# A decoder layer on one core: norm roots on GpSimd, memory transposes ahead of scores, places in a cross tile's list

## The chip, the cores and the metric

The kernel runs on one core of one Trainium2 chip. Its engines are TensorE (PE; its weight loads are listed as PEld), VectorE (DVE), ScalarE (ACT), GpSimd (POOL) and SyncE (SP), each with a queue of its own that it works off in order. The metric is the device time of the program in microseconds; the kernel before took 1657.33 us, the median of three runs (1655.93 to 1659.48).

## The reference

One decoder layer on x of 4 x 1024 tokens, 256 wide, each of three parts followed by a layer norm of its sum with its input:

```
x = layernorm(x + attn(x))        # (x - mean) / sqrt(var + 1e-5)
x = layernorm(x + xattn(x, ctx))
x = layernorm(x + ffn(x))
```

- attn: x times rsqrt(mean(x*x) + eps) times a gain; q, k, v of 16 heads of 64; rotary positions on q and k; attention inside segments of 128 tokens, causal, with 16 memory keys and values a head put in front; an output projection.
- xattn: 16 heads of 16, keys and values from 77 context rows a batch, an output projection, biases.
- ffn: 8 experts, two a token by a softmax router, silu(gate) * up, down, and a shared expert with a sigmoid gate.

So each token row has four roots: one for the mean square of x and three for variances.

## The kernel before

The 4096 tokens are 32 segments of 128 (`SEGS`) and 8 tiles of 512 (`TILES`, four segments each). The program has two blocks. The first, `self_attention`, does attention for all segments and the cross attention and router of tiles 0 to 6; the second, `experts`, does the cross attention of tile 7, the experts, and the last norm.

**The order is written out.** `segment_steps` turns the string `ORDER` into steps for one segment s: `p` (projection chunk, of segment s+1), `r` (transposes of rotated q and k, of s+1), `s` (scores, with the exponential and its row sums on ACT), `n` (normalise on POOL), `t` (transposes of probabilities), `m` (transposes of the memory probabilities), `a` (probabilities times values), `y` (output projection), `x` (transposes of x, of s+2), `g` (rope tables times the root). A capital letter is the segment before: `T3 s1 M1` is the last transposes of segment s-1's probabilities, the second scores of s, the second memory transposes of s-1, and `A0` its values. One list is made for all engines, and each engine goes through it and does what is its own in a step, so a step's place in the list is its place in every queue. Waits between engines are semaphores.

**Two lists are mixed.** `LAYER` is the list of one cross tile; its dots are places for other work. `mixed` spreads the four segments' own steps evenly over the dots, in order. Steps of a cross tile: `n1s`, `n1a` (statistics and sums of the first norm, DVE), `n1r` (its root), `n1n` (scaling and shift, ACT), `tx`, `cq`, `cs` (transposes, queries, scores), `ce` (exponential on ACT, behind a subtraction on POOL), `ca`, `cw` (transposes of probabilities, values), `to`, `co` (output), then `n2s`, `n2a`, `n2r`, `n2n` for the second norm, `t2` and the router. Even tiles have the steps of `CONTEXT` ahead of these. In the second block the same list of tile 7 is mixed with the work of the experts.

**The roots before.** `rsqrt_steps` (L324 to L333) computes 1/sqrt on DVE from an integer shift and subtraction and three rounds of Newton's step, 12 instructions on 128x4 numbers, each waiting for the one before it. For the mean square of x one more instruction takes out the scale (L1197); for a layer norm one more makes the shift (L359). The root of a cross tile's norm is cut into three parts with dots between them (`n1r0 . n1r1 . n1r2`), that of x into three steps `sr` put among the steps of a segment. The final norm's step `fr` does its three parts at once.

**What the other steps of the prediction touch.** `s` writes one score tile of two banks for four heads; the ring of it has one slot. DVE reduces it (L1234), ACT takes four exponentials (L1354), DVE makes the reciprocal (L1241), POOL multiplies (L1052, L1054). Copies of transposes from PSUM are ACT's: probabilities L1365, memory probabilities L1361. The memory part of `a` is L1144, the rest L1153. POOL adds the two halves of a rotation (L1043) which PE then transposes (L1108). L590 transposes the scaled first norm, L618 the cross probabilities, L366 is the norms' scaling on ACT. In the experts L1568 is the shared expert's down product and L1645 the low half of its hidden values; L1531 and L1518 are POOL's indirect DMAs, gathers and scatters.

Of the kernel before, what the change touches and what calls it, by code (L numbers as in the profile page):

```python
# [8 lines left out]
I32 = mybir.dt.int32  # L9
ALU = mybir.AluOpType  # L10
# [3 lines left out]
P = 128  # L14
D = 256
# [29 lines left out]
MAGIC = float(0x5F3759DF)  # L45
PASSES = [(0, 0), (0, 1), (1, 0)]
W_SCALE, X_SCALE, H_SCALE = 64.0, 64.0, 32.0
QKV_X, QKV_W, OUT_X, OUT_W = 16.0, 64.0, 16.0, 64.0

# [81 lines left out]
def attention_steps():  # L131

    work = [("load", 0), ("ss", 0, 0), ("ss", 0, 1), ("ss", 0, 2), ("ss", 0, 3)]
    for step in segment_steps(-1):
        work += [("sr", 0, 0), ("sr", 0, 1), ("sr", 0, 2), step] if step[0] == "gain" else [step]
# [116 lines left out]
RSQRT_STEPS = 12  # L252
# [5 lines left out]
def numbered(steps, uses):  # L258

    first, n = {}, 0  # L260
    for step in steps:
        if step[0] in uses:
# [10 lines left out]
FINAL = {step[1:]: n + RSQRT_STEPS + 1 for step, n in numbered(EXPERTS, {"add": 1, "fs": 2 * NB, "fr": RSQRT_STEPS + 1}).items()  # L273
         if step[0] == "fr"}
# [43 lines left out]
LN_STEPS = 2 * NB + RSQRT_STEPS + 1  # L318
ROUTER_STEPS = 20
PLACE_STEPS = 1 + GB + 15  # L320


def rsqrt_steps(dve, chain, out, var, eps, tmp_a, tmp_b, part=None):

    if part in (None, 0):
        chain.then(dve.tensor_scalar(tmp_a, var, eps, None, ALU.add))
        chain.then(dve.tensor_scalar(tmp_b.bitcast(I32), tmp_a.bitcast(I32), 1, None, ALU.logical_shift_right))
        chain.then(dve.tensor_scalar(out.bitcast(I32), tmp_b.bitcast(I32), -1.0, MAGIC, ALU.mult, ALU.add))
    for n in range(3):
        if part in (None, n):  # L330
            chain.then(dve.tensor_tensor(tmp_b, out, out, ALU.mult))
            chain.then(dve.scalar_tensor_tensor(out=tmp_b, in0=tmp_b, scalar=-0.5, in1=tmp_a, op0=ALU.mult, op1=ALU.mult))
            chain.then(dve.scalar_tensor_tensor(out=out, in0=tmp_b, scalar=1.5, in1=out, op0=ALU.add, op1=ALU.mult))  # L333
# [19 lines left out]
def norm_root(dve, chain, buffers, part):  # L353
    _, ag, rstd, ta, tb, shift = buffers
    if part == 0:
        dve.wait_ge(chain.sem, chain.at)
    rsqrt_steps(dve, chain, rstd[:, :], ag[:, :, 1], LN_EPS, ta[:, :], tb[:, :], part)
    if part == 2:
        chain.then(dve.scalar_tensor_tensor(out=shift[:, :], in0=ag[:, :, 0], scalar=-1.0, in1=rstd[:, :], op0=ALU.mult, op1=ALU.mult))  # L359


def norm_scale(act, buffers, src, dst, signal):

    _, _, rstd, _, _, shift = buffers
# [47 lines left out]
class Cross:  # L412


    def __init__(self, nc, ctx, dram):
# [3 lines left out]
        def sem(name):  # L419
# [10 lines left out]
            ("stats", [P, NB, 6]), ("mean_var", [P, NB, 2]), ("rstd", [P, NB]), ("tmp_a", [P, NB]), ("tmp_b", [P, NB]),  # L430
            ("shift", [P, NB]))]
        self.x1T = self.oxT = self.x2T = sb("x1_transposed", [P, KD, TT])
# [35 lines left out]
        self.s_chain = sem("attention_chain")  # L468
# [58 lines left out]
def cross_pool(pool, c, step):  # L527
# [3 lines left out]
    rw = c.rw  # L531
    if kind == "tx" and step[2] == KD - 1:
# [146 lines left out]
def cross_vector(dve, c, step, chain, route):  # L679
# [35 lines left out]
    if kind == "n1r" or kind == "n2r":  # L715
        norm_root(dve, chain, c.ln, step[2])
# [112 lines left out]
def cross_scalar(act, c, step):  # L829
# [11 lines left out]
    if kind == "n1n":  # L841
        y1 = c.xy[:, T % 3, :, :]
        act.wait_ge(c.s_chain, (2 * T + 1) * LN_STEPS)
        norm_scale(act, c.ln, y1, y1, c.s_x1)
    if kind == "n2n":
        act.wait_ge(c.s_chain, (2 * T + 2) * LN_STEPS)
# [39 lines left out]
def self_attention(nc, c):  # L886
# [6 lines left out]
    with ExitStack() as ctx:  # L893
# [24 lines left out]
        tmp_a = sb("rms_tmp_a", [P, NB])  # L918
        tmp_b = sb("rms_tmp_b", [P, NB])
# [37 lines left out]
        s_rms = sem("rms_chain")  # L957
# [71 lines left out]
        def _(pool):  # L1029
            pool.memset(zero[:, :], 0.0).then_inc(s_static, 1)  # L1030
# [7 lines left out]
            for step in ATTENTION:  # L1038
# [9 lines left out]
                elif kind == "n":  # L1048
# [6 lines left out]
                                       ).then_inc(s_pm, 1)  # L1055
                elif kind == "wc":
# [110 lines left out]
        def _(dve):  # L1167
            rms, chain, route, places = Chain(s_rms, dve), Chain(c.s_chain, dve), Chain(c.s_route, dve), Chain(c.s_place, dve)
# [3 lines left out]
            for step in ATTENTION:  # L1172
# [11 lines left out]
                if kind == "gain":  # L1184
                    n = step[1]
                    if n % NB == 0:
                        dve.wait_ge(rope_in[n // NB % 2], (n // NB // 2 + 1) * 16)
                    dve.tensor_scalar(rope_r[:, n % 2, :, :], rope[:, n // NB % 2, n % NB, :, :], rstd[:, n:n + 1], None, ALU.mult
                                      ).then_inc(s_rope, 1)
                if kind == "sr":  # L1190
                    T, part = step[1:]
                    own = slice(T * NB, T * NB + NB)
                    if part == 0:
                        dve.wait_ge(s_sq, (T + 1) * NB)
                    rsqrt_steps(dve, rms, rstd[:, own], ms[:, own], RMS_EPS, tmp_a[:, :], tmp_b[:, :], part)
                if kind == "sr" and step[2] == 2:
# [644 lines left out]
```

## Time and profile before

| | |
|---|---|
| median of three runs | 1657.33 us |
| the profiled execution | 1659.04 us |
| its span, first to last instruction | 1656.8 us |
| mean granted TensorE clock | 0.946 |
| PE busy | 1417.0 us, 86% |
| DVE busy | 916.3 us, 55% |
| ACT busy | 835.6 us, 50% |
| POOL busy | 612.3 us, 37% |

The page shows one execution. A busy time is a sum over an engine's instructions; waits are not in it, and matmuls are pipelined, so a busy PE is not PE at its peak. A wait is put down to the instruction that came last by the profile. The granted clock is the share of full speed that TensorE was given. A line with a leading time is from the timeline, in order of time; there the number in brackets is how long the engine stood idle before the instruction and what ended that.

### The profile page before, as it was taken

What the parts mean: (1) busy time and instruction counts of PE and PEld (TensorE: products, weight loads), DVE (VectorE), ACT (ScalarE), POOL (GpSimd) and SP (SyncE); (2) the same over time, 40 slices, a digit from 0 to 9 for tenths busy, and PEclk for the clock granted to TensorE, in tenths of its full rate; (3) what the DMA queues carried; (4) which work ended last, traced back from release to release, by engine and by line L of the source; (5) the groups of instructions that cost most, each with busy time, mean ns of one, the idle gap of its engine ahead of it and who ended that gap; (6) DMA issues with size and microseconds to landing.
All of it is one profiled execution on the core that took longest, in us unless ns stands there. A gap on an engine that the chain in (4) does not pass through costs nothing. (4 is left out here: it accounts for less than half of the span.)

```text
span 1656.8 us, 30152 instructions
## 1 busy us (share of the span) xinstructions
PE 1417.0 (86%) x10360; PEld 1006.9 (61%) x10360; DVE 916.3 (55%) x2391; ACT 835.6 (50%) x2367; POOL 612.3 (37%) x631
## 2 busy tenths in 40 slices
PE   3889988799998879979897899898778899999975
PEld 1556566567656656756565576566346577767643
DVE  5554564664656466466646565653343544566465
ACT  4546555555655555555445556455234444444422
POOL 1444443344444334433434444342342051221070
PEclk9999999899999989999999899898889999999988
DMA  6080101000110100011001001000841353344241
GB/s 193 2 275 20 38 20 49 33 21 19 64 38 20 50 32 21 20 64 39 13 26 63 19 21 47 19 11 27 304 178 48 105 198 100 115 145 137 90 137 42
DMA packets 101537, 118.60 MB, mean 72 GB/s; under 512 B 17943, under 2 KB 90180, under 8 KB 101393
## 3 DMA queue, kind: packets, MB, share of 16 engines
q1 hardware_dynamic: 81376, 75.80, 14.2%
q10 hardware_dynamic: 13872, 24.09, 4.4%
q0 software_dynamic: 6144, 16.79, 3.1%
q8 instruction: 91, 1.49, 0.4%
q14 instruction: 54, 0.43, 0.1%
HBM read 64.61 MB, written 52.04 MB: 70 GB/s over the span
## 5 line engine op out<-in xcount | busy, mean ns | idle before, releaser
L1354 ACT ACTIVATE probs<-ps_s,score_bias 128x144 f32<-128x144 f32 x512 | 187.6, 378 | 232.2 <-DVE score_bias L1234 232.1
L1102 PE MATMUL ps_work<-w_qkv_split,x_transposed_split 128*128 128x512 f16 x1152 | 287.3, 390 | 14.8 <-DVE x_transposed_split L1215 8.7
L1043 POOL TENSOR_TENSOR roped<-rot_cos,rot_sin 128x512 f32<-128x512 f32 x128 | 163.7, 1280 | 235.0 <-DVE rot_sin L1230 234.9
L1102 PEld LDWEIGHTS ps_work<-w_qkv_split,x_transposed_split 128*128 128x128 f16 x1152 | 112.3, 101 | 132.5 <-issue 34.5
L1052 POOL TENSOR_TENSOR probs<-probs,sum_reciprocal 128x512 f32<-128x512 f32 x128 | 137.7, 1076 | 138.1 <-DVE sum_reciprocal L1241 138.1
L1227 DVE TENSOR_TENSOR rot_cos<-ps_work,rope_scaled 128x512 f32<-128x512 f32 x128 | 87.7, 685 | 85.9 <-PE ps_work L1102 85.3
L1531 POOL DMA_INDIRECT x_scores<-values_by_expert,pair_place x64 | 61.9, 968 | 178.4 <-DMA values_by_expert<-pairs_out 127.3
L1234 DVE TENSOR_REDUCE score_bias<-ps_s 128x4 f32<-128x576 f32 x128 | 96.3, 752 | 54.5 <-PE ps_s L1124 53.3
L542 POOL TENSOR_TENSOR x_scores<-x_scores,x_max 128x1232 f32<-128x1232 f32 x32 | 72.3, 2260 | 144.1 <-DVE x_max L729 144.1
L1631 DVE SCALAR_TENSOR_TENSOR silu_gate<-ps_m,silu_gate 128x352 f32<-128x352 f32 (+2 forms) x102 | 57.2, 561 | 120.6 <-PE ps_m L1595 65.0
L1720 ACT ACTIVATE silu_gate<-ps_m 128x352 f32<-128x352 f32 (+2 forms) x102 | 50.3, 493 | 108.6 <-PE ps_m L1558 68.8
L1354 ACT ACTIVATION_READ_ACCUMULATOR probs<-ps_s,score_bias 128x1 f32 x512 | 103.9, 203 | 0.0
L1246 DVE SCALAR_TENSOR_TENSOR ads_out_transposed_split<-ps_work,ads_out_transposed_split 128x512 f16<-128x512 f32 x64 | 43.8, 690 | 108.1 <-ACT ads_out_transposed_split L1370 107.8
L1124 PE MATMUL ps_s<-k_transposed,q_transposed 64*128 64x144 f32 x1024 | 100.2, 315 | 0.0
L1365 ACT COPY probs_transposed<-ps_work 128x512 f32<-128x512 f32 x128 | 76.4, 597 | 42.1 <-PE ps_work L1130 39.4
L1614 PE MATMUL ps_m<-w_down_split,x_then_y 128*128 (+1 forms) x702 | 90.6, 274 | 7.7 <-DVE pairs_transposed_split L1664 6.4
L1162 PE MATMUL ps_work<-w_out_split,ads_out_transposed_split 128*128 128x256 f16 x768 | 94.2, 273 | 2.5 <-ACT x_probs_transposed L867 1.9
L1058 POOL TENSOR_TENSOR expert_weights_split<-expert_weights,expert_weights_split 128x768 f16<-128x768 f32 x27 | 44.4, 1645 | 138.2 <-ACT expert_weights L1330 138.2
L1595 PE MATMUL ps_m<-w_gate_split,pairs_transposed_split 128*128 x468 | 83.6, 315 | 9.2 <-ACT pairs_out L1759 7.5
L1124 PEld LDWEIGHTS ps_s<-k_transposed,q_transposed 64*128 64x128 f32 x1024 | 72.1, 191 | 31.3 <-issue 31.3
L1162 PEld LDWEIGHTS ps_work<-w_out_split,ads_out_transposed_split 128*128 128x128 f16 x768 | 74.5, 98 | 24.1 <-issue 3.9
L1144 PE MATMUL ps_work<-mem_probs_transposed,mem_v_blocks 64*128 64x128 f32 x512 | 46.1, 330 | 49.9 <-ACT mem_probs_transposed L1361 47.2
(230 smaller groups left out, 3131.4 us busy)
## 6 DMA issues: line engine op xcount, KB each, us to landing
expert_split<-expert_weights_split ACTq DMA_DIRECT2D x27, 384.0 KB, 2.6
tokens_by_expert<-zero_rows SPq DMA_DIRECT2D x2, 4992.0 KB, 25.2
x_then_y<-tokens_by_expert SPq DMA_DIRECT2D x78, 128.0 KB
values_by_expert<-pairs_out SPq DMA_DIRECT2D x78, 128.0 KB
x_then_y<-in_x SPq DMA_DIRECT2D x8, 512.0 KB, 4.4
x_rows<-x_heads_then_x SPq DMA_DIRECT2D x8, 512.0 KB, 4.9
x_split_rows<-x_transposed_split SPq DMA_DIRECT2D x8, 512.0 KB, 2.7
x_split_loaded<-x_split_rows SPq DMA_DIRECT2D x8, 512.0 KB, 6.4
```

What stands on the lines that cost most here:

```text
L542: pool.tensor_tensor(x, x, bcast(c.mx[:, t % 2, :].rearrange("p (g h) -> p g h", g=KD), 3, NCTX), ALU.subtract).then_inc(c.s_sub, 1)
L1043: pool.tensor_tensor(roped[:, k, :, :].rearrange("p h (s j) -> p s h j", s=2), rot_a[:, k % 2, :].rearrange("p (s h j) -> p s h j", s=2, h=8),
L1052: pool.tensor_tensor(prob[:, heads, 0:SEG], prob[:, heads, 0:SEG], bcast(rc[:, heads], 2, SEG), ALU.mult).then_inc(s_norm, 1)
L1102: ins = pe.matmul(at, xT[:, s % 2, zx, h, :], wqkv[:, zw, h, ch * 512:(ch + 1) * 512], start=(h == 0 and z == 0), stop=(h == KD - 1 and z ...
L1124: ins = pe.matmul(ps_s[:, z, p * NK:(p + 1) * NK], qT[half, cur, 2 * k + p, :], kt[half, cur, 2 * k + p, :], start=False, stop=(p == 1))
L1162: ins = pe.matmul(at[:, 0:D], oT[:, zo, 4 * k + j, :], wo[:, zw, 4 * (j // 2) + 2 * k + j % 2, :], start=(j == 0 and z == 0), stop=(j == 3 ...
L1227: dve.tensor_tensor(rot_a[:, k % 2, :].rearrange("p (q j) -> p q j", q=16), at.rearrange("p (q j) -> p q j", q=16), bcast(cos, 1, 16), ALU ...
L1234: dve.tensor_reduce(nm[:, 4 * k:4 * k + 4].rearrange("p (h z) -> p z h", z=2), ps_s[:, :, 0:2 * NK].rearrange("p z (h k) -> p z h k", h=2) ...
L1354: ins = act.activation(prob[:, 4 * k + h, :], ps_s[:, h % 2, (h // 2) * NK:(h // 2 + 1) * NK], ACT.Exp, bias=nm[:, 4 * k + h:4 * k + h + 1 ...
L1365: act.copy(pT[:, 4 * k:4 * k + 4, :], at.rearrange("p (h t) -> p h t", h=4)).then_inc(drained, 1)
L1595: ins = pe.matmul(ps_m[:, u % 4, 0:I], xq[:, q % 2, zx, k, :], w_e, start=(k == 0 and p == 0), stop=(k == KD - 1 and p == 2))
L1614: ins = pe.matmul(at[:, 0:D], hQ[0:m, q % 2, zh, n * P:(n + 1) * P], w_t, start=(n == 0 and p == 0), stop=(n == len(IT) - 1 and p == 2))
```

## The change

- The integer start and Newton's rounds are gone. A layer norm's root is four instructions on POOL: add of eps, power -0.5, product with the mean, product with -1, each waiting for the one before. That of x's mean square is two, add and power; the scale is now in ACT's square. A tile of -0.5 is set by POOL at the start.
- A root is one step: `n1r` and `n2r` instead of three each, `sr` one instead of three, behind the ninth step of a segment. POOL waits for DVE's sums, ACT's scaling waits for POOL, DVE's rope scaling waits for POOL.
- In `ORDER`, `M1` stands ahead of `s1`.
- `LAYER` has 75 dots before and after. Two are added between `cs11` and `ca00`, one between the first root and `n1n`, one behind `n1n`; the two dots between the parts of each root are gone.

```diff
-ORDER = "g0 T2 s0 p0 n0 p1 T3 s1 M1 p2 r0 n1 A0 s2 t0 r1 p3 Y0 n2 t1 m0 s3 r2 p4 Y1 x0 n3 p5 x1 r3".split()
+ORDER = "g0 T2 s0 p0 n0 p1 T3 M1 s1 p2 r0 n1 A0 s2 t0 r1 p3 Y0 n2 t1 m0 s3 r2 p4 Y1 x0 n3 p5 x1 r3".split()
...
-LAYER = (". . n1s0 . n1s1 . n1a . n1r0 . n1r1 . n1r2 . n1n . . . tx0 . tx1 . . cq0 . cq1 . . cs00 . . cs01 . . cs10 . . ce0 cs11 . . "
+LAYER = (". . n1s0 . n1s1 . n1a . n1r . . n1n . . . . tx0 . tx1 . . cq0 . cq1 . . cs00 . . cs01 . . cs10 . . ce0 cs11 . . . . "
          "ca00 . ca01 . ca02 . ce1 cs20 . cw0 . cs21 . . ca10 . ca11 . ca12 . ce2 cs30 . cw1 . cs31 . . "
-         "ca20 . ca21 . ca22 . ce3 . cw2 . ca30 . ca31 . ca32 . . cw3 . . to0 . to1 . . co0 . co1 . n2s0 . n2s1 . n2a . n2r0 . n2r1 . n2r2 . n2n . . . . "
+         "ca20 . ca21 . ca22 . ce3 . cw2 . ca30 . ca31 . ca32 . . cw3 . . to0 . to1 . . co0 . co1 . n2s0 . n2s1 . n2a . n2r . n2n . . . . "
...
             if b == 2:
-                steps = steps[:6] + [("sr", T + 1, 0)] + steps[6:11] + [("sr", T + 1, 1)] + steps[11:16] + [("sr", T + 1, 2)] + steps[16:]
+                steps = steps[:9] + [("sr", T + 1)] + steps[9:]
...
+def norm_root(pool, buffers, half, s_root, n):
+    _, ag, rstd, shift = buffers
+    pool.tensor_scalar(rstd[:, :], ag[:, :, 1], LN_EPS, None, ALU.add).then_inc(s_root, 1)
+    pool.wait_ge(s_root, ROOT_STEPS * n + 1)
+    pool.tensor_tensor(rstd[:, :], rstd[:, :], half[:, :], ALU.pow).then_inc(s_root, 1)
+    pool.wait_ge(s_root, ROOT_STEPS * n + 2)
+    pool.tensor_tensor(shift[:, :], ag[:, :, 0], rstd[:, :], ALU.mult).then_inc(s_root, 1)
+    pool.wait_ge(s_root, ROOT_STEPS * n + 3)
+    pool.tensor_scalar(shift[:, :], shift[:, :], -1.0, None, ALU.mult).then_inc(s_root, 1)
...
@@ cross_pool
+    if kind == "n1r" or kind == "n2r":
+        n = 2 * T + (kind == "n2r")
+        pool.wait_ge(c.s_chain, (n + 1) * LN_STEPS)
+        norm_root(pool, c.ln, c.half, c.s_root, n)
...
@@ block.gpsimd of self_attention
+                elif kind == "sr":
+                    T = step[1]
+                    own = slice(T * NB, T * NB + NB)
+                    pool.wait_ge(s_half, 1)
+                    pool.wait_ge(s_sq, (T + 1) * NB)
+                    pool.tensor_scalar(rstd[:, own], ms[:, own], RMS_EPS * RMS_SCALE ** 2, None, ALU.add).then_inc(s_rms, 1)
+                    pool.wait_ge(s_rms, 2 * T + 1)
+                    pool.tensor_tensor(rstd[:, own], rstd[:, own], c.half[:, :], ALU.pow).then_inc(s_rms, 1)
...
@@ block.gpsimd of experts
+                if kind == "fr":
+                    g, h = step[1:]
+                    pool.wait_ge(s_final, FINAL[g, h])
+                    norm_root(pool, ln_final, c.half, s_froot, g * GT + h)
...
@@ ACT, first norm's scaling (the second and the last alike)
-        act.wait_ge(c.s_chain, (2 * T + 1) * LN_STEPS)
+        act.wait_ge(c.s_root, ROOT_STEPS * (2 * T + 1))
```

## Rows read from the trace of the kernel before

**Rows 1.** The page: busy us (share) and instructions of each engine.

```profile
PE 1417.0 (86%) x10360; PEld 1006.9 (61%) x10360; DVE 916.3 (55%) x2391; ACT 835.6 (50%) x2367; POOL 612.3 (37%) x631
```

**Rows 2.** Busy time by stretch: length, engines, PEclk, DMA share, GB/s.

```profile
42.00:1158.00 1116.00, 981.98 (x7432) 702.58 (x7434) 638.90 (x1661) 616.10 (x1894) 463.92 (x478) 0.95 0.12 40
```

**Rows 3.** Waits of PE: tile, line, releaser, us in all, times, longest.

```profile
PE ps_work L1144 <- ACT mem_probs_transposed L1361: 47.2, 14, 7.9
PE ps_m L1568 <- DVE hidden_shared L1645: 22.6, 6, 6.1
PE ps_work L618 <- ACT x_scores L862: 14.6, 4, 5.1
PE ps_work L590 <- ACT x_then_y L366: 10.8, 10, 5.0
PE ps_s L1120 <- ACT probs L1354: 10.7, 10, 1.9
PE ps_work L1144 <- DVE rot_sin L1230: 2.6, 2, 1.4
```

**Rows 4.** Timeline of PE at L1144: start, us, instructions, [idle <-releaser].

```profile
322.53 2.08 PE L1144 MATMUL ps_work<-mem_probs_transposed,mem_v_blocks 64*128 64x128 f32 x16 [7.87 <-ACT mem_probs_transposed L1361]
287.40 1.16 PE L1144 MATMUL ps_work<-mem_probs_transposed,mem_v_blocks 64*128 64x128 f32 x16 [3.63 <-ACT mem_probs_transposed L1361]
464.58 1.16 PE L1144 MATMUL ps_work<-mem_probs_transposed,mem_v_blocks 64*128 64x128 f32 x16 [1.42 <-ACT mem_probs_transposed L1361]
```

**Rows 5.** Timeline of all engines, 308 to 323 us, an odd tile's first norm.

```profile
308.82 0.38 DVE L350 BATCH_NORM_AGGREGATE ln_mean_var<-ln_stats 128x2 f32<-128x6 f32 x4
311.22 0.22 ACT L1354 ACTIVATION_READ_ACCUMULATOR probs<-ps_s,score_bias 128x1 f32 x1
312.38 1.26 POOL L1043 TENSOR_TENSOR roped<-rot_cos,rot_sin 128x512 f32<-128x512 f32 x1 [4.43 <-DVE rot_sin L1230]
312.47 1.19 DVE L332 SCALAR_TENSOR_TENSOR ln_tmp_b<-ln_tmp_b,ln_tmp_a 128x4 f32<-128x4 f32 x1
314.06 0.60 PE L1108 MATMUL ps_work<-identity,roped 128*128 128x128 f32 x4
317.83 0.76 DVE L1234 TENSOR_REDUCE score_bias<-ps_s 128x4 f32<-128x576 f32 x1
318.62 0.38 ACT L1354 ACTIVATE probs<-ps_s,score_bias 128x144 f32<-128x144 f32 x1 [6.26 <-DVE score_bias L1234]
320.06 2.07 ACT L366 ACTIVATE x_then_y<-x_then_y,ln_shift,ln_rstd 128x256 f32<-128x256 f32 x4
322.02 0.26 ACT L1361 COPY mem_probs_transposed<-ps_work 128x128 f32<-128x128 f32 x1
```

**Rows 6.** DVE instructions with ln_tmp_b, rms_tmp_b, ln_final_tmp_b, by stretch.

```profile
0.00:1657.00 1657.00, 44.72 (x176) 0.95 0.22 72
0.00:1657.00 1657.00, 32.68 (x88) 0.95 0.22 72
0.00:1657.00 1657.00, 14.42 (x88) 0.95 0.22 72
```

**Rows 7.** POOL groups: line, operation, count | busy us, mean ns | idle.

```profile
L542 POOL TENSOR_TENSOR x_scores<-x_scores,x_max 128x1232 f32<-128x1232 f32 x32 | 72.3, 2260 | 144.1 <-DVE x_max L729 144.1
L1054 POOL TENSOR_TENSOR mem_probs<-probs,sum_reciprocal 128x64 f32<-128x64 f32 x128 | 37.5, 293 | 0.0
L1034 POOL MEMSET chosen_before<- 128x8 f32 x1 | 0.1, 99 | 0.0
```

**Rows 8.** Timeline of DVE at the start of the kernel.

```profile
16.74 0.16 DVE L326 TENSOR_SCALAR rms_tmp_a<-mean_square 128x4 f32<-128x4 f32 x1
19.31 0.27 DVE L1188 TENSOR_SCALAR rope_scaled<-rope_tile,rms_reciprocal 128x96 f32<-128x96 f32 x1
```

**Rows 9.** Timeline of the last norm, DVE and ACT.

```profile
1648.87 0.17 DVE L326 TENSOR_SCALAR ln_final_tmp_a<-ln_final_mean_var 128x4 f32<-128x4 f32 x1
1651.45 2.07 ACT L366 ACTIVATE out_tile<-acc,ln_final_shift,ln_final_rstd 128x256 f32<-128x256 f32 x4 [10.60 <-DVE ln_final_shift L359]
```

More of the change, by code:

```diff
@@ L134, in attention_steps @@
     for step in segment_steps(-1):
-        work += [("sr", 0, 0), ("sr", 0, 1), ("sr", 0, 2), step] if step[0] == "gain" else [step]
+        work += [("sr", 0), step] if step[0] == "gain" else [step]
     own = []
@@ L272 @@
 LO = numbered(EXPERTS, {"hi": 1})
-FINAL = {step[1:]: n + RSQRT_STEPS + 1 for step, n in numbered(EXPERTS, {"add": 1, "fs": 2 * NB, "fr": RSQRT_STEPS + 1}).items()
-         if step[0] == "fr"}
+FINAL = {step[1:]: n for step, n in numbered(EXPERTS, {"add": 1, "fs": 2 * NB, "fr": 0}).items() if step[0] == "fr"}
 SIL = 3
@@ L315, in then @@
         self.eng.wait_ge(self.sem, self.at)
-LN_STEPS = 2 * NB + RSQRT_STEPS + 1
+LN_STEPS, ROOT_STEPS = 2 * NB, 4
 ROUTER_STEPS = 20
 PLACE_STEPS = 1 + GB + 15
[L323 to L333, printed above, removed]
 def norm_stats(dve, chain, buffers, src, blocks):
@@ L350, in norm_sums @@
         dve.bn_aggr(ag[:, t, :], st[:, t, :]).then_inc(chain.sem, 1)
[L353 to L359, printed above, removed]
+def norm_root(pool, buffers, half, s_root, n):
[7 more added lines that the diff above has]
+    pool.tensor_scalar(shift[:, :], shift[:, :], -1.0, None, ALU.mult).then_inc(s_root, 1)
 def norm_scale(act, buffers, src, dst, signal):
-    _, _, rstd, _, _, shift = buffers
+    _, _, rstd, shift = buffers
     for t in range(NB):
@@ L429, in __init__ @@
         self.ln = [sb(f"ln_{part}", shape) for part, shape in (
-            ("stats", [P, NB, 6]), ("mean_var", [P, NB, 2]), ("rstd", [P, NB]), ("tmp_a", [P, NB]), ("tmp_b", [P, NB]),
+            ("stats", [P, NB, 6]), ("mean_var", [P, NB, 2]), ("rstd", [P, NB]),
             ("shift", [P, NB]))]
+        self.half = sb("minus_half", [P, NB])
         self.x1T = self.oxT = self.x2T = sb("x1_transposed", [P, KD, TT])
@@ L714, in cross_vector @@
         norm_sums(dve, chain, c.ln, c.s_step)
-    if kind == "n1r" or kind == "n2r":
-        norm_root(dve, chain, c.ln, step[2])
     if kind == "cs":
@@ L956, in self_attention @@
         s_sq = sem("squares_ready")
-        s_rms = sem("rms_chain")
+        s_rms = sem("rms_root_ready")
+        s_half = sem("half_ready")
         s_rope = sem("rope_scaled_ready")
@@ L1029, in _ @@
         def _(pool):
+            pool.memset(c.half[:, :], -0.5).then_inc(s_half, 1)
             pool.memset(zero[:, :], 0.0).then_inc(s_static, 1)
@@ L1167, in _ @@
         def _(dve):
-            rms, chain, route, places = Chain(s_rms, dve), Chain(c.s_chain, dve), Chain(c.s_route, dve), Chain(c.s_place, dve)
+            chain, route, places = Chain(c.s_chain, dve), Chain(c.s_route, dve), Chain(c.s_place, dve)
             dve.wait_ge(s_g, 16)
@@ L1186, in _ @@
                     if n % NB == 0:
+                        dve.wait_ge(s_rms, 2 * (n // NB + 1))
+                    if n % NB == 0:
                         dve.wait_ge(rope_in[n // NB % 2], (n // NB // 2 + 1) * 16)
@@ L1189, in _ @@
                                       ).then_inc(s_rope, 1)
[L1190 to L1196, printed above, removed]
-                    rms.then(dve.tensor_scalar(rstd[:, own], rstd[:, own], 1.0 / (QKV_X * QKV_W), None, ALU.mult))
                 if kind == "w":
@@ L1317, in _ @@
                         act.wait_ge(s_sq, n)
-                    act.activation(square[:, :], c.xy[:, T % 3, b, :], ACT.Square, scale=float(D) ** -0.5,
+                    act.activation(square[:, :], c.xy[:, T % 3, b, :], ACT.Square, scale=RMS_SCALE * float(D) ** -0.5,
                                    accum_out=ms[:, n:n + 1]).then_inc(s_sq, 1)
@@ L1699, in _ @@
                     norm_sums(dve, final, ln_final, s_step)
-                if kind == "fr":
-                    for part in range(3):
-                        norm_root(dve, final, ln_final, part)
         @block.scalar
```

15 lines of the change are left out of this document (7 added, 8 removed).

## The prediction

> **What bounds the kernel now.** I read the page's head first. TensorE (PE) is busy 86% of the span, the next engine 55% [rows 1]. The work falls in two blocks: attention with the cross attention mixed in, to 1158 us, and the experts from 1166 us. In the first, PE is idle 134 of 1116 us and runs at a mean granted clock of 0.95, while DVE, ACT and POOL are busy 639, 616 and 464 us [rows 2]. So PE sets the time, and what can be won is what its queue waits for. PE's waits [rows 3] name few places. First stands L1144, the memory matmuls of step `a`: 47.2 us in 14 waits for ACT's copy of the transposed memory probabilities (L1361), and 2.6 us for DVE. Then L618, the cross transposes, 14.6 us behind the exponential of the cross scores; L590, the transposes of the first norm's result, 10.8 us; L1568, in the experts, 22.6 us behind DVE (L1645).
>
> The timeline around PE's waits shows L1144's as a few long ones [rows 4]. Three of the kind of 7.87 us (the others 7.88 and 7.32) stand at the first norm of an odd tile; four stand at the second norm of an even tile (3.63; the others 3.01, 5.33 and 2.54); nine smaller ones share the other 12.2 us of 49.8. The three long ones have one story [rows 5]. DVE has the means and variances by 309.2 us. It then works through the 13 root instructions, in three parts between its other steps, to 317.8; the middle part holds one of 1.19 us, where the undisturbed ones take 0.16 [rows 6], because POOL's L1043 (1.26 us) runs beside it. Only then comes the reduction for second scores (317.83). ACT, in order, waits 6.26 us for that, does four exponentials, then the norm's four scalings (2.07 us), and only then the 0.26 us copy, which ends at 322.3. PE had long made the transposes, and was through with what is ahead of step `a` at 314.66 (L1108's end).
>
> **The parts of the change.** *Memory transposes ahead of second scores.* On ACT the copy now stands behind the copy of the last probabilities and ahead of the second exponentials. In the case of [rows 5]: the root moves to POOL, the norm's scalings now stand ahead of the probabilities' copy; they can start when the first exponentials are through (311.4) and the root is there. 311.4 + 2.07 + 0.6 + 0.26 = 314.4, and PE comes at 314.66. So 7.9 goes to about nothing; the three give 22 of 23.1 us. At the second norm ACT's order changes alike, but with the norm's scalings and the transposes of x2 nearer: I take 11 of 14.5. Of the nine small ones, some wait for a free bank, which a swap doesn't give: 6 of 12.2. Together 39. What is late next is the score ring: it has one slot, so the third scores wait for the second exponentials, which now end later by the two copies ahead (0.9 us); PE has step `a` (1.16 us for its memory part at full clock [rows 4], the rest behind it) to spend before it asks, which covers them. Nothing is added on PE.
>
> *Roots by POOL.* DVE loses 13 instructions for each of 32 roots (8 for x, 16 in the cross layer, 8 final). Those that touch the second temporary alone, 11 of 13, are 44.7, 32.7 and 14.4 us [rows 6], some 92 us, of which at 0.164 us each, the mean of the final group's 88 (14.42 / 88), only 58 would be there: 34 us is the blocking by POOL. POOL gains 4 instructions for each of 24 and 2 for each of 8, 112 in all. The nearest rows are the 128x64 product, 293 ns, and the 128x8 memset, 99 ns [rows 7]: I take 0.2 us for add and products with 0.1 us between dependent ones. The power isn't in the trace: bounded by 0.1 us (memset) below and 2.3 us (the widest product, [rows 7]) above. I take 0.5 us, nearer to the 0.29 us of the small product since four elements a partition are little work in any loop. A root is then 0.2 + 0.5 + 0.2 + 0.2 + 0.3 = 1.4 us; 32 are some 40 us, 30 of them in block one where POOL has 652 us idle. Behind it in POOL's queue stand the rotation's sums and the normalised probabilities; whoever needs them (the transposes L1108 and L1130) comes some microseconds later, as L1108 at 314.06 for a sum that ended before [rows 5]. The new wait of POOL for DVE's sums holds nothing up: its next work comes from later steps of DVE's queue.
>
> [rows 5] show a 128x4 DVE instruction stretched to the length of the POOL instruction beside it. The Trainium skill (SBUF — State Buffer, Who interferes with whom) has it that the pair of ports that DVE shares with GpSimd is locked for a whole instruction, and goes to whoever started first. It speaks against the change as well: a long power would keep DVE's two-input work out for its length; by it the sum is as below if the power is short, and is the slower rival's if it is long.
>
> *At the start*, DVE's root stands between its first weight split and the rope scaling, from 16.74 to 19.31 us [rows 8], and the weight splits behind it pace PE. POOL, idle then, can do it while DVE splits the first weights: a gain of 2 us (bounds 0 and 2.6). The Trainium skill (GPSIMD Engine Reference, Instruction dispatch) gives about 6 us for the first call of a freshly loaded function; by that the first root ends no earlier than DVE's did, the 2 us are not won, and the sum is higher by 2 to 3. No row here shows it.
>
> *Four more places.* The list of a cross tile has 75 dots before and after: two more between the last scores of the second block and the first cross transposes, one more on either side of the first norm's scaling, and four fewer around the removed parts of the roots (two net from the second norm). A dot is worth some 1.7 steps of attention. In even tiles a step `a` and scores now come between ce0 and ca00, over 5 us of PE work, so the waits of up to 5.1 us at L618 go: 12 of 14.6 us. The scaling ahead of L590 has its root 3 us or more sooner: 6 of 10.8. The second norm loses places that its shorter root no longer needs.
>
> *Experts.* In the tail each of the last four norms has its 13 DVE instructions in 2.58 us (1648.87 to 1651.45, [rows 9]). Three stand ahead of the subtraction L1645 for which PE waits up to 6.1 us [rows 3]: 3 x 2.5 = 7.5. The last goes from 2.6 to 1.4: 1.2. I take off 1 for the gathers behind the root in POOL's queue: 8. In the first group's loop four roots leave DVE (10.4 us at most); PE is near full there, I take 3.
>
> **The sum.** Waits of PE in block one: 39 + 12 + 6 = 57. Not all reaches the end, as the other 50 or so us of its waits there (for exponentials, copies of keys, cross copies) are of the same make and grow when PE comes sooner: bounds 15 and 57, I take 60%, 34. Clock: after a long wait PE runs at half level: 16 matmuls of L1144 take 2.08 us there, 1.16 at the upper level [rows 4]. A mean of 0.95 is 0.05 x 2 x 1116 = 112 us at the lower level; were half of it gone, PE would be 28 us shorter at most. I take 7. Start 2, experts 11. 34 + 7 + 2 + 11 = 54. The profiled execution took 1659.0 us (span 1656.8): 1605. The median shown is 1657.3, 1.7 below, so 1604.
>
> **Rivals.** *The waits move.* A wait at L1144 is replaced by one at the next scores (one slot, L1120) or by the transposes of the rotated tiles behind a POOL that does 1.4 us more. For it: L1120 already waits 10.7 us for the exponentials [rows 3]. Against: the arithmetic of [rows 5] leaves 5 us there. Then 15 of 57 come through, nothing from the clock, 9 of the experts: 25, 1633. The same time would come from a power of 2 us.
> *All of it comes through*, as PE is the bound and three other engines have slack: 57 + 15 for the clock + 2 + 11 = 85, 1573. Against: such chains are seldom so kind.
> *The change doesn't do what it says*: DVE's relief is hidden in block one and only the tail speaks: 9, 1648.
> *Slower: the power is slow.* One mechanism: POOL's queue, at the root. Each root then delays the scaling on ACT, with the copies queued behind it, and POOL's rotation sums. In [rows 5] POOL's root may end 311.4 against a start of 309.3, so up to a power of about 1.5 us it is free; beyond it, each of 32 roots costs the excess. 54 / 32 = 1.7, so from a power of 3.2 us the gain is eaten. At 4 us: 32 x 2.5 = 80, less 54: 26 slower, 1683. For it: an operation unlike all others here. Against: no POOL instruction in the trace is as long, at 300 times the elements.
>
> **How the numbers follow.** Forecast (1590 to 1620) 50%; the waits move (to 1643) 24%; all comes through 13%; only the tail 6%; slow power 7%. What can be told from no change is 0.2%, 3.3 us. Faster: 50 + 24 + 13 and most of the tail's 6, less a little for error, 91%; same 2%; slower 7%. The range leaves out the tail case and the slow power above, and part of the best below: 1576 to 1643.
>
> **What would show it.** In the profile after: L1144's wait for L1361 under 12 us and no piece of 7 us; L618's under 4; DVE some 100 us less busy; a POOL root of 1.4 us from add to last product; out_tile's scaling within 2 us of the last sums; a clock over 0.95. The forecast is wrong if L1120, L1108 or L1130 take up what L1144 loses, or if the power's row is over 1.5 us.

## The result and the profile after

The changed kernel takes 1558.63 us (median of four runs, 1557.80 to 1560.06) against 1656.63 us of the kernel before, run beside it: ratio 0.9409 [0.9392, 0.9426], 98 us less. The forecast was 1604 us, the range 1576 to 1643. It is faster, as forecast, but by nearly twice as much, and outside the range.

The profiled execution took 1560.06 us (span 1558.0). Its head, the line that answers to [rows 1]:

```profile
PE 1392.3 (89%) x10360; PEld 984.7 (63%) x10360; DVE 819.3 (53%) x1975; ACT 829.3 (53%) x2365; POOL 666.2 (43%) x744
```

DVE has lost 416 instructions and 97 us, POOL has gained 113 instructions and 54 us, and PE is busy 25 us less with the same instructions.

The stretches of the span tell where the time went. Both traces are divided where the second block starts (POOL's memset of silu_gate), at the routed experts' first product, at the second round of gathers and at the end. The columns are: stretch, length, busy us and instructions of PE, PEld, DVE, ACT and POOL, granted clock, DMA share, GB/s. The kernel before:

```profile
0.00:1165.00 1165.00, 1003.00 (x7534) 713.48 (x7534) 664.59 (x1719) 633.94 (x1928) 471.76 (x492) 0.95 0.14 45
1165.00:1269.00 104.00, 77.85 (x440) 47.76 (x440) 41.76 (x89) 39.52 (x59) 45.61 (x41) 0.85 0.59 207
1269.00:1574.00 305.00, 284.04 (x2115) 214.54 (x2116) 158.66 (x429) 141.00 (x342) 63.29 (x66) 0.99 0.39 122
1574.00:1657.00 83.00, 52.10 (x273) 31.15 (x271) 51.28 (x156) 21.14 (x39) 31.59 (x32) 0.84 0.29 89
```

The kernel after:

```profile
0.00:1063.60 1063.60, 981.41 (x7534) 692.06 (x7534) 588.34 (x1433) 630.02 (x1928) 506.89 (x565) 0.97 0.15 49
1063.60:1171.00 107.40, 74.59 (x438) 47.11 (x439) 39.88 (x75) 35.57 (x54) 46.08 (x45) 0.87 0.60 202
1171.00:1479.00 308.00, 285.35 (x2121) 215.93 (x2120) 148.90 (x364) 142.57 (x345) 72.32 (x87) 0.99 0.39 121
1479.00:1558.00 79.00, 50.95 (x271) 29.56 (x268) 42.18 (x103) 21.13 (x39) 40.87 (x48) 0.83 0.30 94
```

Block one is 101.4 us shorter. PE's busy time in it fell by 21.6 us, its idle time (length less busy) from 162.0 to 82.2, by 79.8. Block two as a whole gave nothing: its last stretch is 4 us shorter, its first two are 3.4 and 3 longer.

Some of PE's waits in block one after (tile, line, releaser, us in all, times, longest; L583 and L1143 are the L590 and L1144 of [rows 3]):

```profile
PE ps_s L1119 <- ACT k_transposed L1337: 8.6, 12, 1.2
PE ps_s L1119 <- ACT probs L1347: 8.1, 10, 1.5
PE ps_work L583 <- ACT x_then_y L353: 6.0, 8, 3.4
PE ps_work L623 <- ACT x_probs_transposed L858: 3.2, 3, 1.5
PE ps_work L583 <- ACT k_transposed L1337: 2.1, 2, 1.1
PE ps_work L1143 <- ACT mem_probs_transposed L1354: 1.1, 1, 1.1
```

At L1143, 49.8 us of waits have become 1.1. Those at the cross transposes (14.6) are gone, those at the first norm's transposes went from 10.8 to 6.0, with 2.1 for copies of keys. Most other waits did not grow, as I had thought; they fell. One did grow: the transposes of the second norm's result wait 4.2 us for its scaling, 0.8 before. Three of before that [rows 3] does not hold:

```profile
PE ps_work L630 <- ACT x_probs_transposed L867: 8.5, 9, 1.8
PE ps_work L630 <- DVE x_scores L723: 6.1, 2, 3.1
PE ps_work L1108 <- ACT q_transposed L1348: 4.4, 5, 2.1
```

L630, the cross values, was 14.6 and is 3.2 (L623 after); L1108 was 4.4 and is 1.1.

ACT's largest wait in block one, in total, is that of the exponentials for DVE's reduction of the scores (`score_bias`), which stood behind pieces of the roots in DVE's queue. Before and after:

```profile
ACT probs L1354 <- DVE score_bias L1234: 232.1, 119, 6.3
ACT probs L1347 <- DVE score_bias L1227: 184.2, 114, 5.0
```

It fell by 48 us. The experiments come back to it.

The timeline of an odd tile's first norm, which answers to [rows 5], after (start, us, engine, instruction):

```profile
286.40 0.38 DVE L335 BATCH_NORM_AGGREGATE ln_mean_var<-ln_stats 128x2 f32<-128x6 f32 x4
286.87 0.23 POOL L340 TENSOR_SCALAR ln_rstd<-ln_mean_var 128x4 f32<-128x4 f32 x1 [1.34 <-DVE ln_mean_var L335]
287.18 1.04 POOL L342 TENSOR_TENSOR ln_rstd<-ln_rstd,minus_half 128x4 f32<-128x4 f32 x1
288.29 0.20 POOL L344 TENSOR_TENSOR ln_shift<-ln_mean_var,ln_rstd 128x4 f32<-128x4 f32 x1
288.58 0.24 POOL L346 TENSOR_SCALAR ln_shift<-ln_shift 128x4 f32<-128x4 f32 x1
288.89 2.07 ACT L353 ACTIVATE x_then_y<-x_then_y,ln_shift,ln_rstd 128x256 f32<-128x256 f32 x4
291.46 0.27 ACT L1354 COPY mem_probs_transposed<-ps_work 128x128 f32<-128x128 f32 x1
293.75 1.16 PE L1143 MATMUL ps_work<-mem_probs_transposed,mem_v_blocks 64*128 64x128 f32 x16
```

POOL, idle 1.34 us, starts 0.09 us behind DVE's sums. The root takes 1.95 us, the scaling starts 2.1 us after the sums, and the copy ends 2.0 us ahead of the product that had waited for it for 7.87 us. That product takes 1.16 us, not 2.08.

### The profile page after: what moved, and what is told of

Same layout as the page of the kernel before. It is cut to its first block and busy times, and to the rows that moved or that the text cites. A ratio compares the mean times of both kernels' runs of the same rounds, so it can differ in the third digit from the quotient of the medians.

```text
span 1558.0 us, 29815 instructions
## 1 busy us (share of the span) xinstructions
PE 1392.3 (89%) x10360; PEld 984.7 (63%) x10360; DVE 819.3 (53%) x1975; ACT 829.3 (53%) x2365; POOL 666.2 (43%) x744
## 5 line engine op out<-in xcount | busy, mean ns | idle before, releaser
L1347 ACT ACTIVATE probs<-ps_s,score_bias 128x144 f32<-128x144 f32 x512 | 187.6, 379 | 184.3 <-DVE score_bias L1227 184.2
L1101 PEld LDWEIGHTS ps_work<-w_qkv_split,x_transposed_split 128*128 128x128 f16 x1152 | 110.7, 101 | 137.4 <-issue 37.3
L1161 PE MATMUL ps_work<-w_out_split,ads_out_transposed_split 128*128 128x256 f16 x768 | 97.7, 279 | 0.7 <-DVE ads_out_transposed_split L1239 0.7
L1516 POOL DMA_INDIRECT tokens_by_expert<-x_to_scatter,pair_place x64 | 62.9, 983 | 63.3 <-DVE tile_expert L816 31.9
L1593 PE MATMUL ps_m<-w_up_split,pairs_transposed_split 128*128 x468 | 83.7, 315 | 1.8 <-DVE x_then_y L1671 1.8
```

The costliest lines, as they stand in the source:

```text
L1101: ins = pe.matmul(at, xT[:, s % 2, zx, h, :], wqkv[:, zw, h, ch * 512:(ch + 1) * 512], start=(h == 0 and z == 0), stop=(h == KD - 1 and z ...
L1161: ins = pe.matmul(at[:, 0:D], oT[:, zo, 4 * k + j, :], wo[:, zw, 4 * (j // 2) + 2 * k + j % 2, :], start=(j == 0 and z == 0), stop=(j == 3 ...
L1347: ins = act.activation(prob[:, 4 * k + h, :], ps_s[:, h % 2, (h // 2) * NK:(h // 2 + 1) * NK], ACT.Exp, bias=nm[:, 4 * k + h:4 * k + h + 1 ...
L1516: pool.indirect_dma_start(pairs_dram[g], bass.IndirectOffsetOnAxis(ap=c.idx[:, g, z, b:b + 1], axis=0), x2g[:, j % 2, t, :], None).then_in ...
L1593: ins = pe.matmul(ps_m[:, u % 4, 0:I], xq[:, q % 2, zx, k, :], w_e, start=(k == 0 and p == 0), stop=(k == KD - 1 and p == 2))
```

## The experiments

The change has three parts: S, the swap of `M1` and `s1`; R, all roots on POOL; D, the dots. In R the root stands in one step where its first part stood, and the dots between the parts follow it. Six runs try the other combinations; one of them, that of D alone, has only two of D's three edits. Four further runs take single costs away or add them, two try more. "Block one" is up to the memset of silu_gate; each of its figures is from one traced execution. The kernel after and the two kernels below that differ from it only behind block one ended block one at 1063.7, 1062.6 and 1065.8 us, so 3 us there can't be told from nothing.

**S alone** (before, with one string changed):

```diff
-T3 s1 M1 p2
+T3 M1 s1 p2
```

> The kernel before with M1 ahead of s1 in ORDER, nothing else. Theory one (each wait has a cause of its own and its removal reaches the end whole): L1144's 49.8 us of waits fall under 10, the clock gives some 10, the rest of block one stays: about 1605 us. Rival (the swap only helps together with the roots, because the long waits are the DVE root's and the scaling's): L1144 keeps 25 us or more, 1635 us.

1613.23 us, 0.9738 [0.9680, 0.9795]; block one ends at 1122.5, 42.6 sooner. Waits of PE in block one:

```profile
PE ps_s L1120 <- ACT probs L1354: 19.2, 17, 2.0
PE ps_work L590 <- ACT x_then_y L366: 14.3, 8, 5.7
```

L1144's wait for the copy falls from 47.2 to 1.6, and here the rival's taking back is seen: L1120's for the exponentials goes from 10.7 to 19.2, L590's from 10.8 to 14.3. PE's idle time falls by 36 us.

**D in part, alone** (before, with the two dots more ahead of `ca00` and the second norm's root without dots between its three parts; the first norm is left as it was):

```diff
-ce0 cs11 . . 
+ce0 cs11 . . . . 
...
-n2a . n2r0 . n2r1 . n2r2 . n2n
+n2a . n2r0 n2r1 n2r2 . n2n
```

> The kernel before with two dots more between cs11 and ca00 and two fewer between the parts of the second norm's root, so 75 as before. Theory one: L618's 14.6 us go, the waits at L1144 stay: about 1640 us. Rival (places also move the long waits of L1144 about, as every later step of a tile stands elsewhere among the segments' steps): L1144 changes by over 15 us either way, outside 1630 to 1650 us.

1656.69 us, 1.0018 [0.9992, 1.0044]: nothing, where 1640 was expected. Waits of PE in block one:

```profile
PE ps_work L1144 <- ACT mem_probs_transposed L1361: 56.3, 18, 7.9
PE ps_work L610 <- ACT mem_probs_transposed L1361: 10.9, 4, 3.3
```

L618's 14.6 us fell to 2.9, as the prediction has it, but its place was taken: L1144's waits grew by 9, and L610's for the same copy from 1.4 to 10.9 us. What the whole of D does alone was not run.

**R alone** (after, with the old `ORDER` and the old number of dots about the steps):

```diff
-T3 M1 s1 p2
+T3 s1 M1 p2
...
-n1a . n1r . . n1n . . . . tx0
+n1a . n1r . . . n1n . . . tx0
...
-ce0 cs11 . . . . 
+ce0 cs11 . . 
...
-n2a . n2r . n2n
+n2a . n2r . . . n2n
```

> All roots by POOL's power; ORDER as before, LAYER's dots as in the kernel before (the dots between the parts of a root kept behind it). Theory one: the 13 DVE instructions leave the way of the second scores' reduction, so the 7 us waits of L1144 shrink to 3 or so; DVE 95 us less busy; 1610 us. Rival (POOL's root of 1.8 us is hidden, but DVE's relief is too, and only the swap counts): 1645 us.

1607.64 us, 0.9711 [0.9657, 0.9765]; block one ends at 1113.8, 51.3 sooner. Its waits:

```profile
PE ps_work L1143 <- ACT mem_probs_transposed L1354: 34.7, 18, 4.2
PE ps_work L583 <- ACT x_then_y L353: 10.6, 15, 3.2
PE ps_s L1119 <- ACT k_transposed L1337: 8.3, 11, 1.2
PE ps_work L611 <- ACT x_scores L853: 6.9, 5, 1.9
PE ps_s L1119 <- ACT probs L1347: 4.4, 5, 1.9
```

This is the run that the forecast had no room for. The wait that it was built on is still there (34.7 of 47.2), and yet 51 us are won. ACT's wait for DVE's reduction is 203.0 us, 29 less than before.

**The pairs.** S and D with the root on DVE, R and D, and R and S. In S and D, D is whole: the first norm has its edit too, with all three parts of the root together.

```diff
-n1a . n1r0 . n1r1 . n1r2 . n1n . . . tx0
+n1a . n1r0 n1r1 n1r2 . . n1n . . . . tx0
```

> Swap and places as in the changed kernel, all roots still on DVE: the three parts of a cross norm's root stand together where the changed kernel has its one step, the root of x in three steps as before. Theory one: as the changed kernel less what the roots alone give: 1585 us. Rival (the swap takes away what the roots would have won, since both shorten the same waits): within 10 us of the changed kernel, 1565 us. A third: the undivided DVE root holds up the reduction of the second scores by 3 us or more at once and costs more than the divided one: 1600 us or over.

1604.32 us, 0.9690 [0.9635, 0.9744], where 1585 was expected; L1120's wait for the exponentials stands at 17.3 us. The third case of the expectation had the time, but the kernel is 9 us faster than S alone, so the undivided root did not cost more than the divided one with D's places.

> The changed kernel with M1 back behind s1. Theory one: the copy of the memory probabilities stands behind the second exponentials again, L1143 waits 15 to 25 us in all: 1585 us. Rival (with roots on POOL the exponentials come early enough): L1143 under 8 us, within 8 us of the changed kernel's 1558.6.

1588.08 us, 0.9591 [0.9549, 0.9633]; L1143's wait stays, 33.4 us, more than the 15 to 25 expected. L1119's for the exponentials is 5.4.

> The changed kernel with LAYER's dots as before (the freed ones kept behind the roots, none added at cs11). Theory one: L611 waits 10 us or more again, the rest stays: 1572 us. Rival (DVE's relief alone brings the cross scores early): L611 under 4 us, 1560 us.

1568.12 us, 0.9476 [0.9432, 0.9519]. L1143's wait is 1.1 us, and L611's 3.1, where 10 was expected. L1119's for the exponentials is half of what S alone has, though over twice what R alone has:

```profile
PE ps_s L1119 <- ACT probs L1347: 9.8, 8, 2.3
```

All eight kernels, block one by the trace (PE's idle time is the length less PE's busy time):

| parts | median us | block one ends | PE busy | PE idle | DVE busy |
|---|---|---|---|---|---|
| none | 1656.6 | 1165.2 | 1003.0 | 162 | 665 |
| D in part | 1656.7 | 1163.3 | 1003.7 | 160 | 676 |
| S | 1613.2 | 1122.5 | 996.1 | 126 | 663 |
| R | 1607.6 | 1113.8 | 989.4 | 124 | 586 |
| S, D | 1604.3 | 1107.4 | 986.7 | 121 | 665 |
| R, D | 1588.1 | 1096.0 | 983.6 | 112 | 588 |
| R, S | 1568.1 | 1076.0 | 983.2 | 93 | 584 |
| R, S, D | 1558.6 | 1063.7 | 981.4 | 82 | 588 |

In block one, R gives 51 alone, 47 on top of S and 44 on top of S and D; S gives 43 alone, 38 on top of R and 32 on top of R and D. Without D the two hardly take from each other; with it they take more, and how much can't be said without a run of the whole of D alone. D in part gives 2 alone, which is within the spread, and D gives 15, 18 and 12 us on top of S, R and both.

**A longer root.** After, with two more powers in each of the 24 norms' roots, whose results are not used; a power taking some 1.04 us, the root is about 2.3 us longer.

```diff
-LN_STEPS, ROOT_STEPS = 2 * NB, 4
+LN_STEPS, ROOT_STEPS = 2 * NB, 6
...
-    pool.tensor_tensor(rstd[:, :], rstd[:, :], half[:, :], ALU.pow).then_inc(s_root, 1)
+    pool.tensor_tensor(shift[:, :], rstd[:, :], half[:, :], ALU.pow).then_inc(s_root, 1)
...
+    pool.tensor_tensor(shift[:, :], rstd[:, :], half[:, :], ALU.pow).then_inc(s_root, 1)
...
+    pool.tensor_tensor(rstd[:, :], rstd[:, :], half[:, :], ALU.pow).then_inc(s_root, 1)
```

> The changed kernel with two more powers in each of the 24 layer-norm roots, in the chain (their results are written over), so a root on POOL lasts some 2.3 us longer. Theory one (POOL's root is hidden up to about 1.5 us of power and costs its excess at each root beyond): 24 x 2.3 = 55 us at most, taken as 40: 1600 us. Rival (there is room behind the root in every stage): under 12 us, 1570 us.

1596.75 us, 0.9636 [0.9593, 0.9679], 38 more than after. Block one has 14 of the roots and is 31 us longer, 2.2 us for each, in all as much as was added. Where it comes out:

```profile
PE ps_work L654 <- ACT x_heads_then_x L357: 11.0, 15, 4.4
PE ps_s L1123 <- ACT probs L1351: 10.3, 10, 2.6
PE ps_work L587 <- ACT x_then_y L357: 10.1, 6, 5.7
```

L654 and L587 are the transposes of the second and the first norm's result; they waited 4.2 and 6.0 us in the kernel after. PE's idle time grows by 18 us, which is 1.3 for each root, and its busy time by 13, at a granted clock of 0.96 instead of 0.97. So some 0.9 us of each root's 2.2 did not come out as waiting, and PE's slower running cost as much.

**The final roots on DVE.** After, with the eight `fr` steps on DVE as before.

```diff
-                if kind == "fr":
-                    g, h = step[1:]
-                    pool.wait_ge(s_final, FINAL[g, h])
-                    norm_root(pool, ln_final, c.half, s_froot, g * GT + h)
...
+                if kind == "fr":
+                    for part in range(3):
+                        norm_root_dve(dve, final, ln_final, part)
```

> The changed kernel with the last norm's eight roots on DVE as before, all else as changed. Theory one (they were worth 8 to 11 us, as forecast, and other things made the experts' block no shorter): 1567 us. Rival (POOL's root of 1.9 us against 2.6 on DVE gains little, and loses some to the gathers behind it in POOL's queue): between 1557 and 1562 us.

1567.21 us, 0.9469 [0.9427, 0.9511]: these eight roots are worth 8.6 us. By the traces block two is 5.5 us longer, 499.8 for 494.3, and PE's wait for hidden_shared is 19.3 us instead of 12.1.

**The roots of x on DVE.** After, with these eight roots as twelve instructions on DVE, in one step.

```diff
-                    pool.tensor_scalar(rstd[:, own], ms[:, own], RMS_EPS * RMS_SCALE ** 2, None, ALU.add).then_inc(s_rms, 1)
...
-                    pool.tensor_tensor(rstd[:, own], rstd[:, own], c.half[:, :], ALU.pow).then_inc(s_rms, 1)
...
+                    rsqrt_steps(dve, rms, rstd[:, own], ms[:, own], RMS_EPS * RMS_SCALE ** 2, tmp_a[:, :], tmp_b[:, :])
```

> The changed kernel with the eight roots of x on DVE again, in the changed kernel's one place, 12 dependent instructions with the scale left in ACT's square; all other roots on POOL. Theory one (what counts is DVE's time, in proportion: these roots were 33 of the 92 us counted on DVE, and block one won some 45 us by the roots): 1572 us. Rival (they stand where nothing waits for DVE, and the 45 us belong to the norms of the cross tiles): under 1562 us.

1575.72 us, 0.9510 [0.9481, 0.9538], 17 more.

**DVE's time without the chain.** After, with a copy of the old root on DVE, undivided, in the places of the 14 cross norms of block one, with no one waiting for its result.

```diff
+    if (kind == "n1r" or kind == "n2r") and T + 1 < TILES:
...
+        dve.wait_ge(chain.sem, chain.at)
+        rsqrt_steps(dve, c.dead_chain, out[:, :], ag[:, :, 1], LN_EPS, ta[:, :], tb[:, :])
```

> The changed kernel with DVE also doing the 13 old root instructions, undivided, at the 14 cross norms of block one, into tiles that nobody reads; ACT still waits for POOL's root alone. Theory one (DVE's queue is what the old root cost, since the reductions and rotations stand behind it): block one gives back 25 us or more, 1585 us. Rival (it was the scaling on ACT that came late, waiting for the end of DVE's divided root): under 8 us, 1566 us.

1583.01 us, 0.9563 [0.9540, 0.9587], 24 more. Block one of these two, the kernel with the roots of x on DVE first:

```profile
0.00:1078.00 1078.00, 985.98 (x7534) 696.08 (x7534) 611.16 (x1528) 629.37 (x1928) 497.06 (x549) 0.97 0.15 49
```

and with the unused roots:

```profile
0.00:1087.00 1087.00, 992.00 (x7534) 699.45 (x7534) 625.09 (x1614) 629.79 (x1928) 506.81 (x565) 0.96 0.15 48
```

The windows stop 0.8 us short of the block's end. To its end DVE is busy 23.3 and 37.3 us more than after, and block one ends 15.1 and 24.2 us later: 0.65 us for each us of DVE in both. In the second no result is later because it is computed in another way, and POOL's power takes 1.04 us as after; DVE's queue alone is late. (R alone: 51.3 us for 79 us off DVE, 0.65 again; with a spread of 3 us, that the three agree so well is in part luck.) ACT's wait for DVE's reduction shows the way, 22 us more than the 184.2 after:

```profile
ACT probs L1371 <- DVE score_bias L1251: 206.5, 116, 5.3
```

**Weights later.** After, with the loads of the routed experts 3 to 7 spread over the shared expert's pieces, not all queued ahead of the third tile's rows. (Its first two tiles' rows were loaded ahead of the weights in both.)

```diff
-    filler = [loads + [("weights", e) for e in range(NE)]]
+    filler = [loads + [("weights", e) for e in range(3)]]
+    later = [("weights", e) for e in range(3, NE)]
...
+        if n % 3 == 0 and n > 0 and later:
+            piece += [later.pop(0)]
```

> The changed kernel with the loads of five of the eight routed experts' weights (3 to 7) spread over the shared experts' pieces instead of all ahead of them in SP's queue. Theory one (PE's wait of 17.1 us at the third tile's rows is for a transfer queued behind the weight loads, with the DMA engines near full): that wait falls under 4 us and the block's first stage is 10 us shorter or more: 1547 us. Rival (the scatters on POOL and the cross tile's chain set the end of that stage, so PE's wait is hidden): within 3 us of the changed kernel, 1557 us.

1540.61 us, 0.9306 [0.9278, 0.9335], 18 less than after. The last load of routed weights, the load of the third tile's rows and the product that needs them in the kernel after (SPq is SyncE's queue):

```profile
1107.81 1.22 SPq L1442 DMA_DIRECT2D w_down_split<-expert_split  x1
1109.14 0.53 SPq L1458 DMA_DIRECT2D x_split_loaded<-x_split_rows  x1
...
1117.60 1.86 PE L1556 MATMUL ps_m<-x_split_loaded,w_gate_split 128*128 128x512 f16 x4 [17.11 <-issue]
```

The load of the rows is issued at 1109.1, behind 24 loads of weights, and PE, idle for 17.1 us, starts at 1117.6. The profile names no releaser; the run does. Here the load is issued at 1091.8, no such wait is left, and the stretch up to the routed experts' first product takes 89 us instead of 107:

```profile
1065.00:1154.00 89.00, 73.00 (x436) 46.84 (x437) 40.58 (x77) 35.47 (x53) 46.72 (x45) 0.91 0.73 243
```

**Rope scaling on POOL too.** The kernel of the last run, with the 32 `gain` steps moved from DVE to POOL.

```diff
-                if kind == "gain":
...
-                    dve.tensor_scalar(rope_r[:, n % 2, :, :], rope[:, n // NB % 2, n % NB, :, :], rstd[:, n:n + 1], None, ALU.mult
+                elif kind == "gain":
...
+                    pool.tensor_scalar(rope_r[:, n % 2, :, :], rope[:, n // NB % 2, n % NB, :, :], rstd[:, n:n + 1], None, ALU.mult
```

> The kernel with the weight loads spread, and besides the 32 scalings of the rope tables by the root of x (13.6 us on DVE) on POOL at the same steps. Theory one (in block one a us taken from DVE gives some 0.65 us of time: 0.65 by the dead roots, 0.63 by the roots of x, wherever they stand): 9 us less than with the weight loads alone, 1532 us. Rival (a rotation waits for its table, so a slower scaling on POOL takes the place of DVE's and nothing is won): within 3 us of 1541.

1534.54 us, 0.9266 [0.9241, 0.9292], 6 less again, the best of all. But DVE lost 20 us in block one (589.0 to 569.3), and block one ended only 4.1 us sooner: 0.2 for each us, not 0.65. So 0.65 holds for the roots and not for any DVE work. Why is open. ACT's wait for DVE's reduction fell here too, by 12 us (185.6 to 173.5), so that wait alone does not set the price. And of the scaling's 22 us on DVE, 32 at the median of 0.26 us would be 8; the mean is 0.69, as some lasted as long as the POOL instruction beside them. From the kernel after:

```profile
351.03 2.25 POOL L535 TENSOR_TENSOR x_scores<-x_scores,x_max 128x1232 f32<-128x1232 f32 x1 [2.35 <-DVE x_max L720]
351.06 2.28 DVE L1189 TENSOR_SCALAR rope_scaled<-rope_tile,rms_reciprocal 128x96 f32<-128x96 f32 x1
```

## Why the prediction missed

**Held: where the waits are, and that they go.** L1144's waits: 39 us forecast, 48.7 measured (49.8 to 1.1). L618's: 12 of 14.6 forecast, all 14.6 measured. L590's: 6 forecast, 4.8 of its own wait, less 2.1 for copies of keys that came up. Start: 2 forecast; the first rope scaling starts at 15.98 us instead of 19.31 [rows 8], and the first scores at 41.01 instead of 42.69, 1.7. The swap's story stands by itself too: S alone takes L1144 from 47.2 to 1.6. The copy in front took the time that the arithmetic of [rows 5] gave it.

**Failed: the discount, "I take 60%, 34".** This is the term that was mis-sized. PE's idle time in block one fell by 79.8 us. The three named waits fell by 66 of it (75.2 to 9.2), so I was low by 9 on the waits themselves; the discount of 23 was wrong outright, and another 14 came from waits that I had not priced at all. The reason given for the discount was that the other waits are "of the same make and grow when PE comes sooner". S alone bears it out (L1120 10.7 to 19.2, L590 10.8 to 14.3), and the swap makes this debt at the score ring with R in place too, only smaller: 4.4 in R to 9.8 in R and S, 5.4 in R and D to 8.1 after. What I left out is that R lowers the same waits by more (19.2 to 9.8 on top of S, 17.3 to 8.1 on top of S and D), so that the kernel after has 8.1 where the kernel before had 10.7. It is DVE's reduction (L1234) that releases the exponentials, and ACT's wait for it is 232.1 us before, 203.0 with R alone and 184.2 after.

**Failed: DVE's relief was priced by the waits that its own line stood in.** I counted R only as what moved the root ahead of the first norm's scaling. The rows named ACT's copies and exponentials as PE's releasers, and in [rows 5] ACT itself waited 6.26 us for DVE's reduction behind 13 root instructions. R alone gives 51 us in block one, with 34.7 us of L1144's wait left. The run with unused roots shows the cause without the power, the swap or any data path: 37 us of root instructions put back into DVE's queue, and ACT's wait for the reduction with them, cost 24. Most of the 37 us is their own time: 182 instructions at 0.164 us [rows 6] would be 30 of the 38 us that the trace gives them. How much the stretched ones of before cost (1.19 us instead of 0.16, [rows 5]) was not tried apart. The lock that the Trainium skill describes (SBUF — State Buffer, Who interferes with whom) fits [rows 5] and the two lines at 351 us shown with the last run, where DVE's scaling starts 0.03 us behind POOL's product and lasts as long; no run here tests it.

**Failed: clock, 7 forecast, about 22 measured.** PE's busy time fell by 21.6 us in block one with the same 7534 matmuls, and the granted clock rose from 0.95 to 0.97. By the prediction's own working that is some 26 us (0.05 x 1165 less 0.03 x 1064), with clocks known to a hundredth. The forecast took a quarter of its bound of 28. In every row of the table of eight PE's idle and busy times fall together, apart from D in part.

**Failed: the experts, 11 forecast, nothing measured.** The last norm is quicker, if by less than worked out (1.99 us from the root's first instruction to the scaling instead of 2.58, [rows 9], where 1.4 was forecast), and PE's wait for hidden_shared, 22.6 us in [rows 3], is 12.1. The gain was there: the run with the final roots on DVE is 8.6 us slower. What I missed is a load that took some 5 us of it back. In the middle of the shared expert PE waited 17.1 us instead of 12.1 for rows queued behind weights; this wait is 9.9 to 12.1 us in the four kernels with all roots on DVE and 15.9 to 17.4 in the eight others that have this order of loads. The stretch of 308 us was no shorter either. Block two is 494.3 us after and 491.6 before, and took 489.4 to 494.6 in four kernels with the same block two, so 3 us can't be told. Removing the wait for the rows gave 18 us, more than all that I had put on this block.

**The power.** Forecast 0.5 us, measured 1.04 (1.14 in the final norms); a root 1.95 us, not 1.4:

```profile
L342 POOL TENSOR_TENSOR ln_rstd<-ln_rstd,minus_half 128x4 f32<-128x4 f32 x16 | 16.6, 1036 | 1.3
L342 POOL TENSOR_TENSOR ln_final_rstd<-ln_final_rstd,minus_half 128x4 f32<-128x4 f32 x8 | 9.1, 1137 | 0.7
L1054 POOL TENSOR_TENSOR rms_reciprocal<-rms_reciprocal,minus_half 128x4 f32<-128x4 f32 x8 | 8.3, 1038 | 0.7
```

The group means are the last numbers before the second bar. For 3.3 us of powers in each of 24 roots the slow-power rival's rule, free up to about 1.5 us and the excess beyond it, gives 24 x 1.8 = 43 us, and 38 were measured. In block one alone it was 2.2 us for each root instead of 1.8; 1.3 of the 2.2 is PE's idle time. So the rule has the size, and one run can't tell where "free" ends. That the power was short is why the rival lost. The first power at the start took 1.04 us, like all others. The Trainium skill (GPSIMD Engine Reference, Instruction dispatch) gives about 6 us for a first call of a freshly loaded function; nothing of the kind is in this trace, and the start gained what its rows said.

**The rivals.** "All of it comes through" (1573) was nearest in mechanism and 14 us too slow: it had 57 for the waits, where PE's idle time fell by 80, 15 for the clock, where it was 22, and 11 for the experts. "The waits move" holds for S alone (in part) and for the part of D that was run alone (in full), not for the three together. Two of the recorded sums are off by a us, which changes nothing: 1605 less 1.7 is 1603, and 15 and 9 are 24.

**Open.** What the whole of D is worth alone. The part that was run takes L618's wait and gets it back at L1144 and L610, both behind the copy that S puts in front. On top of R, where L1143 keeps 33.4 us, D takes the cross transposes' wait (L611, 6.9 us) and 4.6 of the first norm's (L583, 10.6 to 6.0, with 2.1 for keys come up), and it is the first norm's dots that the run of D in part leaves as they were. Open too is why rope scaling's DVE time was worth so little.

## What to carry to other kernels

Do not price a relief by the waits that name the relieved engine: follow each releaser one step further back, and if several of the bounding engine's releasers wait for the same queue, the relief counts at all of them, though that queue's engine is busy only 55%. An edit that makes a debt at one ring (the swap at the scores) and one that lowers the waits there belong in one sum; a discount on all waits alike misses both. Before giving a stage a gain, look for a wait further on that will take it back: here a load queued behind others it did not need, worth 18 us.

## What the runs showed of the hardware

- POOL's power on 128x4 takes 1.04 us (1.14 in the final norms), an add 0.23 (0.38 there), a product of two tiles 0.20, one with a scalar 0.24 to 0.26, with 0.06 to 0.09 us between dependent ones; the power is some 5 times a product of the same size.
- POOL's scaling of 128x96 by a column takes 0.55 us (the last run), DVE's 0.27 where nothing held it [rows 8], 0.43 on average before and 0.69 after:

```profile
L1056 POOL TENSOR_SCALAR rope_scaled<-rope_tile,rms_reciprocal 128x96 f32<-128x96 f32 x32 | 17.5, 548 | 0.1
```

- With 80 us less idle time in block one, PE spent 22 us less on the same matmuls at a granted clock of 0.97 instead of 0.95: block one became 1.27 us shorter for each us of idle time that went.
